# Early norms with a load for each operand and split statistics, values in all slots, K and Q by token halves, and a reordered SyncE list

### Which function is being tuned?

```python
def attn(x):                       # inside: q, k, v of shape (8, 16, 4096, 64)
    q, k, v = (heads(x @ W.T) for W in (Wq, Wk, Wv))   # heads: reshape + transpose
    # the reshapes and the einsums are over the axes as written in the reference:
    att = softmax(einsum('nqhd,nkhd->nhqk', q, k) / sqrt(64), axis=3)
    out = einsum('nhqk,nkhd->nqhd', att, v).reshape(N, S, D)
    return out @ Wo.T + bo

def ffn(x):
    def step(c, xt):
        ft = sigmoid(xt @ wf.T + c @ uf.T + bf)
        it = sigmoid(xt @ wi.T + c @ ui.T + bi)
        gt = tanh(xt @ wc.T + c @ uc.T + bc)
        return ft * c + it * gt
    c_final = scan(step, c0, x)
    return tanh(x @ wo.T + c_final @ uo.T + bo)

x = x + layernorm(attn(layernorm(x)))
x = x + layernorm(ffn(layernorm(x)))
```

### Which lines change?

The early norm loads its two operands separately, each by a semaphore of its own (`ez` at slot 6 of 8, three slots before its statistics at slot 1; `exr` at slot 1, four before its use at slot 5; before, both were issued at slot 1 and used from slot 3); `exl` gets memory of its own, where it shared that of `ez`. The statistics of a tile are taken in two halves, in two slots. V groups, which stood in the first slots of a block, are put in slots 0, 1, 4, 5, 8, 9, 12 and 13; K and Q of a block come by halves of its tokens, and the scores wait for a half of Q twice a block. In the last block that is projected (n = 6) the groups stay in V, K, Q order. Z goes behind the other group of its slot, the copies out of `ps_o` and the transposes of the input tiles move by one slot, and SyncE's list puts the values' loads first and the store of Z and the input's load last. Left out of the diff: the addresses of small tiles and the names of the semaphores.

```diff
@@ -25,33 +25,31 @@
             + [("Q", 0, i // 2, i % 2) for i in range(8)])
 
 
+def fill(n, i):
+
+    if n == NB - 1:
+        return ("F", 0, i // 3, i % 3)
+    if n == NB - 2:
+        if i < 8:
+            return ("V", n + 1, i // 2, i % 2)
+        return ("K" if i < 16 else "Q", n + 1, i % 4, i // 4 % 2)
+    tt, j = i // 6, i % 6
+    if j < 2:
+        return ("V", n + 1, tt, j)
+    return ("KQ"[tt % 2], n + 1, j - 2, tt // 2)
+
+
 def slot_groups(G):
 
     if G >= NG:
         return {128: [("Z", 7, 2, 0), ("Z", 7, 2, 1)],
                 130: [("Z", 7, 3, 0), ("Z", 7, 3, 1)]}.get(G, [])
     n, s = G // 16, G % 16
-    out = []
     zt, zh = s // 4, s % 4
-    if zh < 2:
-        if zt < 2:
-            if n > 0:
-                out.append(("Z", n - 1, 2 + zt, zh))
-        else:
-            out.append(("Z", n, zt - 2, zh))
-    if n < NB - 1:
-        first = (s // 4) * 6 + (0, 1, 2, 4)[zh]
-        for i in range(first, first + (1 if zh < 2 else 2)):
-            if i < 8:
-                out.append(("V", n + 1, i // 2, i % 2))
-            elif i < 16:
-                out.append(("K", n + 1, (i - 8) // 2, i % 2))
-            else:
-                out.append(("Q", n + 1, (i - 16) // 2, i % 2))
-    else:
-        first = (s // 4) * 6 + (0, 1, 2, 4)[zh]
-        for i in range(first, first + (1 if zh < 2 else 2)):
-            out.append(("F", 0, i // 3, i % 3))
+    first = zt * 6 + (0, 1, 2, 4)[zh]
+    out = [fill(n, i) for i in range(first, first + (1 if zh < 2 else 2))]
+    if zh < 2 and (zt >= 2 or n > 0):
+        out.append(("Z", n - 1, 2 + zt, zh) if zt < 2 else ("Z", n, zt - 2, zh))
     if n == 6 and s in MV_SLOTS:
         out.append(("M", 0, MV_SLOTS[s], 0))
     return out
@@ -139,7 +137,8 @@
     oP = region(12288)
     oBO = region(4096)
     oXR = region(8192)
-    oM = region(2048)
+    oM = region(1728)
+    oEXL = region(2048)
 
     wq, wk, wv, wo = (at(n, [128, 8192], BF16, o) for n, o in
                       (("wq", oWQ), ("wk", oWK), ("wv", oWV), ("wo", oWO)))
@@ -160,7 +159,7 @@
     bo_bc = at("bo_bc", [128, D], F32, oBO)
     ez = at("ez", [128, D], F32, oXR)
     exr = at("exr", [128, D], F32, oXR + 4096)
-    exl = at("exl", [128, D], BF16, oXR)
+    exl = at("exl", [128, D], BF16, oEXL)
     xrb = [at(f"xrb{i}", [128, D], F32, oP + 4096 * i) for i in range(2)]
     xln2 = [at(f"xln2_{i}", [128, D], BF16, oP + 8192 + 2048 * i) for i in range(2)]
     xl = ([at(f"xl{i}", [128, D], BF16, oXZ + 2048 * i) for i in range(4)]
...
@@ -330,9 +329,9 @@
 
         def scores(G):
             n = G // 16
-            if G % 16 == 0:
-                t.wait_ge(e_act, ACT_CNT[BN[("Q", n, 3, 1)]])
-                t.wait_ge(e_dve, DVE_CNT[BN[("Q", n, 3, 1)]])
+            if G % 8 == 0:
+                t.wait_ge(e_act, ACT_CNT[BN[("Q", n, 3, G % 16 // 8)]])
+                t.wait_ge(e_dve, DVE_CNT[BN[("Q", n, 3, G % 16 // 8)]])
             if G == 0:
                 t.wait_ge(d_c, 16 * 4)
             if G >= 2:
@@ -437,7 +436,7 @@
                 group(key)
             if G >= 3:
                 values(G - 3)
-            if n < 6 and s % 4 == 2:
+            if n < 6 and s % 4 == 3:
                 flip1((n + 2) * 4 + s // 4)
             if n == 6 and s in (2, 5, 8, 11):
                 flip2((2, 5, 8, 11).index(s))
@@ -508,7 +507,7 @@
 
 
     def vector(v):
-        def stats1(u):
+        def stats1a(u):
             r = u % 2
             xi = xhead[u % 4] if u < 8 else xin[r]
             if u < 8:
@@ -516,9 +515,17 @@
             else:
                 v.wait_ge(d_x[r], 16 * (u // 2 - 3))
             v.bn_stats(bst[r][:, 0:6], xi[:, 0:512])
+
+        def stats1b(u):
+            r = u % 2
+            xi = xhead[u % 4] if u < 8 else xin[r]
             v.bn_stats(bst[r][:, 6:12], xi[:, 512:1024]).then_inc(s_bs, 1)
             v.wait_ge(s_bs, u + 1)
             v.bn_aggr(mv[r][:], bst[r][:]).then_inc(s_bn, 1)
+
+        def stats1(u):
+            stats1a(u)
+            stats1b(u)
 
         def apply1(u):
             r = u % 2
@@ -583,36 +590,54 @@
                 v.wait_ge(s_pv, G - 1)
             v.transpose(pt[G % 2][:], pn[G % 2][:]).then_inc(s_tr, 1)
 
-        def post_stats(u):
+        def post_stats_a(u):
             r = u % 2
             z = ez if u < 8 else zb[r]
             if u < 8:
-                v.wait_ge(d_el, 32 * (u + 1))
+                v.wait_ge(d_ez, 16 * (u + 1))
             else:
                 v.wait_ge(d_lz[r], 32 * (u // 2 - 3))
             v.bn_stats(bst1[r][:, 0:6], z[:, 0:512])
+
+        def post_stats_b(u):
+            r = u % 2
+            z = ez if u < 8 else zb[r]
             v.bn_stats(bst1[r][:, 6:12], z[:, 512:1024]).then_inc(p_bs1, 1)
             v.wait_ge(p_bs1, u + 1)
             v.bn_aggr(mv1[r][:], bst1[r][:]).then_inc(p_bn1, 1)
 
+        def post_stats(u):
+            post_stats_a(u)
+            post_stats_b(u)
+
         def post_x1(u):
             r = u % 2
             v.wait_ge(p_n1, u + 1)
             v.tensor_tensor(xrb[r][:], xrb[r][:], zb[r][:], AL.add).then_inc(p_x1, 1)
 
-        def post_stats2(u):
+        def post_stats2_a(u):
             r = u % 2
             x1 = exr if u < 8 else xrb[r]
             v.wait_ge(p_x1, u + 1)
             v.bn_stats(bst2[r][:, 0:6], x1[:, 0:512])
+
+        def post_stats2_b(u):
+            r = u % 2
+            x1 = exr if u < 8 else xrb[r]
             v.bn_stats(bst2[r][:, 6:12], x1[:, 512:1024]).then_inc(p_bs2, 1)
             v.wait_ge(p_bs2, u + 1)
             v.bn_aggr(mv2[r][:], bst2[r][:]).then_inc(p_bn2, 1)
 
+        def post_stats2(u):
+            post_stats2_a(u)
+            post_stats2_b(u)
+
         def post_apply(u):
             r = u % 2
             v.wait_ge(p_r2, u + 1)
-            if u >= 10:
+            if 1 <= u < 8:
+                v.wait_ge(d_exl, 16 * u)
+            elif u >= 10:
                 v.wait_ge(p_t2, u - 1)
             elif u >= 8:
                 v.wait_ge(s_big, len(BIG))
@@ -684,24 +709,30 @@
                 rowmax(G)
             if 2 <= G <= NG + 1:
                 ptrans(G - 2)
+            if G % 4 == 0 and 4 <= G <= 96:
+                flip1_out(G // 4 + 7)
             for key in gs[1:]:
                 evict(key)
-            if G < NG and n < 6:
-                u = (n + 2) * 4 + s // 4
+            if n < 6:
+                u = G // 4 + 8
                 if s % 4 == 0:
-                    stats1(u)
+                    stats1a(u)
                 elif s % 4 == 1:
+                    stats1b(u)
+                elif s % 4 == 2:
                     apply1(u)
-                elif s % 4 == 3:
-                    flip1_out(u)
-            if 32 <= G < 96:
+            if 32 <= G <= 96:
                 e = (G - 32) // 8
-                if G % 8 == 3:
-                    post_stats(e)
+                if G % 8 == 0 and e > 0:
+                    post_apply(e - 1)
+                elif G % 8 == 1:
+                    post_stats_a(e)
+                elif G % 8 == 3:
+                    post_stats_b(e)
                 elif G % 8 == 6:
-                    post_stats2(e)
+                    post_stats2_a(e)
                 elif G % 8 == 7:
-                    post_apply(e)
+                    post_stats2_b(e)
             if n == 6 and s in (3, 6, 9, 12):
                 flip2_out(s // 3 - 1)
             if n == 7 and s in (1, 3, 5, 7):
@@ -840,7 +871,9 @@
                 evict(key)
             if 32 <= G < 96 and G % 8 == 4:
                 post_norm((G - 32) // 8)
-            if G >= 4 and G % 2 == 0:
+            if 5 <= G < 112 and G % 2 == 1:
+                oevict((G - 5) // 2)
+            elif G >= 112 and G % 2 == 0:
                 oevict((G - 4) // 2)
 
         for n in range(1, NB):
@@ -936,17 +969,18 @@
             n, s = G // 16, G % 16
             if 1 <= G <= NG:
                 normp(G - 1)
-            if G < NG and n < 6 and s % 4 == 1:
+            if n < 6 and s % 4 == 2:
                 rstd1((n + 2) * 4 + s // 4)
-            if 32 <= G < 96:
+            if 32 <= G <= 96:
                 e = (G - 32) // 8
                 if G % 8 == 4:
                     post_r1(e)
                 elif G % 8 == 5:
                     g.wait_ge(p_n1, e + 1)
+                    g.wait_ge(d_exr, 16 * (e + 1))
                     g.tensor_tensor(exr[:], exr[:], ez[:], AL.add).then_inc(p_x1, 1)
-                elif G % 8 == 7:
-                    post_r2(e)
+                elif G % 8 == 0 and e > 0:
+                    post_r2(e - 1)
             if G < 96 and G % 3 == 1:
                 precast(G // 3)
         for u in range(8, 32):
@@ -1018,13 +1052,17 @@
             s.wait_ge(d_pre[w], 64)
             s.dma_start(out=fwt[w][:], in_=fw_scr[w]).then_inc(d_fw[w], 16)
 
-        def early_load(u):
+        def early_z_load(u):
             s.wait_ge(d_zs[u % 2], 16 * (u // 2 + 1))
             if u >= 1:
-                s.wait_ge(d_exl, 16 * u)
```

(56 more changed lines are left out.)

### What does the profiler show before the change?

How to read it: one execution, slowest core, us unless ns; L and a number is a source line. 1 busy time by engine, 2 the same in 40 slices (tenths; PEclk the granted TensorE clock), 3 DMA queues, 4 the chain that set the end, 5 groups by cost and what they waited for, 6 DMA issues and landing times.

```text
span 1439.2 us, 25930 instructions; the slowest of 8 cores (1426.5 to 1439.2 us)
## 1 busy us (share of the span) xinstructions
PE 1318.3 (92%) x8256; PEld 739.5 (51%) x8256; DVE 823.0 (57%) x1447; ACT 562.3 (39%) x1570; POOL 423.3 (29%) x887
## 2 busy tenths in 40 slices
PE   3878998978798898999999999999999999999993
PEld 1646675755556475765444444444444444444441
DVE  3446785877768686567454554545445453226774
ACT  1226664555555555456322222222222222213664
POOL 4014443554444454233110010101101010002887
PEclk9989999999999999999999999999999999999997
DMA  9975777666676674872742222222222112019784
GB/s 195 167 121 124 140 137 159 154 120 178 147 183 138 157 177 126 289 268 82 259 137 88 88 88 74 88 84 93 103 86 91 45 59 73 1 29 336 265 291 190
DMA packets 126372, 202.52 MB, mean 141 GB/s; under 512 B 72704, under 2 KB 78848, under 8 KB 123136
## 3 DMA queue, kind: packets, MB, share of 16 engines
q1 hardware_dynamic: 110256, 175.71, 39.3%
q0 software_dynamic: 15984, 25.17, 13.1%
HBM read 158.91 MB, written 83.89 MB: 169 GB/s over the span
## 4 chain that ended last, share of the span: by engine, by line
PE 68%; DMA 15%; DVE 6%; issue 3%; POOL 3%; SPq 3%; ACT 1%; POOLq 0%; DVEq 0%; ACTq 0%
PE ps_s L413 10%; PE ps_s L425 10%; PE ps_big L425 10%; PE ps_big L413 10%; PE ps_big L300 6%; DMA exr<-xr 6%; PE ps_big L326 4%; PE ps_big L288 3%; PE ps_big L309 3%; PE ps_s L484 3%; PE ps_o L484 2%; DMA wv<-wvT 2%; DMA xl_scr<-exl 2%; PE ps_big L484 2%; SPq L1010 2%
## 5 line engine op out<-in xcount | busy, mean ns | idle before, releaser
L906 POOL TENSOR_SCALAR pn<-p,rl 128x128 bf16<-128x128 f32 x512 | 181.8, 371 | 353.2 <-DVE rl L573 352.7
L808 ACT ACTIVATE p<-ps_s,nm 128x128 f32<-128x128 f32 x512 | 181.5, 368 | 230.1 <-DVE nm L577 225.7
L288 PE MATMUL ps_big<-wv,xT 128*128 128x512 bf16 x512 | 133.2, 409 | 26.7 <-DVE zb L559 13.6
L300 PE MATMUL ps_big<-xT,wq 128*128 128x256 bf16 x1024 | 127.2, 280 | 17.2 <-DVE zb L559 14.2
L300 PE MATMUL ps_big<-xT,wk 128*128 128x256 bf16 x1024 | 123.4, 275 | 1.5 <-DMA wk<-wkT 0.7
L645 DVE SCALAR_TENSOR_TENSOR ti<-ti,tg 128x512 f32<-128x512 f32 x64 | 44.2, 690 | 140.6 <-ACT tg L857 140.6
L326 PE MATMUL ps_big<-wo,zT 128*128 128x512 bf16 x512 | 121.8, 382 | 0.8 <-ACT zT L819 0.8
L300 PEld LDWEIGHTS ps_big<-xT,wq 128*128 128x128 bf16 x1024 | 99.9, 100 | 31.6 <-issue 18.7
L300 PEld LDWEIGHTS ps_big<-xT,wk 128*128 128x128 bf16 x1024 | 98.7, 99 | 13.3 <-issue 1.9
L808 ACT ACTIVATION_READ_ACCUMULATOR p<-ps_s,nm 128x1 f32 x512 | 104.9, 205 | 0.0
L577 DVE TENSOR_REDUCE nm<-ps_s 128x4 f32<-128x512 f32 x128 | 87.8, 686 | 28.7 <-PE ps_s L345 27.4
(11 more groups left out here) (154 smaller groups left out, 2429.2 us busy)
## 6 DMA issues: line engine op xcount, KB each, us to landing
z_scr<-zb SPq DMA_DIRECT2D x32, 512.0 KB, 7.3
h<-x_scr SPq DMA_DIRECT2D x32, 512.0 KB, 6.6
out<-h SPq DMA_DIRECT2D x32, 512.0 KB, 3.5
xin<-x SPq DMA_DIRECT2D x28, 512.0 KB, 6.8
zb<-z_scr SPq DMA_DIRECT2D x24, 512.0 KB, 4.3
xrb<-xr SPq DMA_DIRECT2D x24, 512.0 KB, 3.5
x_scr<-xrb SPq DMA_DIRECT2D x24, 512.0 KB, 2.9
vst<-v_scr SPq DMA_DIRECT2D x64, 128.0 KB, 8.2
```

What stands on the lines that cost most here:

```text
L288: mm = t.matmul(bank[:], xT[n % 2][:, ft * 512 + i * 128:ft * 512 + (i + 1) * 128], wv[:, ft * D + half * 512:ft * D + half * 512 + 512], ...
L300: mm = t.matmul(bank[:, e * 256:(e + 1) * 256], w[:, ft * D + c * 128:ft * D + (c + 1) * 128], xT[n % 2][:, ft * 512 + half * 256:ft * 512 ...
L808: ex = a.activation(p32[G % 2][:, c], psS[G % 2][:, c], AF.Exp, bias=nm[G % 2][:, pk:pk + 1], accum_out=ls[G % 2][:, pk:pk + 1])
L906: op = g.tensor_scalar(pn[G % 2][:, c], p32[G % 2][:, c], rl[G % 2][:, pk:pk + 1], 1.0, AL.mult, AL.mult)
```

### What were the times without the change?

| | before |
|---|---|
| time, median of 3 | 1448.91 us |
| the profiled execution's own time | 1440.71 us |
| its span, slowest core (all: 1426.5 to 1439.2) | 1439.2 us |
| PE busy | 1318.3 us (92%) |
| DVE busy | 823.0 us (57%) |
| ACT busy | 562.3 us (39%) |
| POOL busy | 423.3 us (29%) |
| DMA moved | 202.52 MB |
| chain that ended last, by engine | PE 68%, DMA 15%, DVE 6%, issue 3%, POOL 3%, SPq 3% |

### What was expected?

TensorE's pace was the floor, with VectorE's late loads holding it above that. Four blocks gain 50 us at 4.25 us a slot, 3 us are lost elsewhere: 1449 - 47 = 1402 us, 8 times in 10 between 1388 and 1426.

### Did it help?

The changed kernel takes 1378.63 us (median; 1375.51 to 1401.26), against 1448.82 us for the kernel before on the same chip. The profiled execution took 1375.51 us; that of before took 1440.71 us, which is 8 us under the median of its kernel, so the two traces explain 65 of the 70 us.

The account below looks back on a forecast made before the run.

Parts of the forecast that it names:

- What bounds the stage: Attention stage: TensorE bounds it at 4.04 us a slot only where nothing holds its neighbours up; early norms make 5.0 to 5.1.
- The forecast's ceiling of 63 us: Four blocks with early norms: at TensorE's pace 259 us instead of about 322, so at most 63 us gained.
- 4.25 us a slot: Four blocks with early norms: the pace taken after the change, 272 us in all, a gain of 50 us.
- 60 us a block: VectorE's list in the early-norm blocks: its work of about 60 us a block was to stay.
- Losses that were forecast: Whole kernel: 3 us lost to late landings and the later copies out of ps_o.
- The DMA share: Blocks with early norms: DMA's share was to go from 0.7 to about 0.85, and landings to grow.
- The four blocks had been put at 322 us: Early-norm blocks before the change: about 4 x 80.5 = 322 us.
- The stages counted as unchanged: Stages outside the four blocks: they keep their work, and nothing was counted for them.
- The forecast's rival: Tighter slots: early loads, x1 store and SyncE's list collide, about 1470 us; slower by over 1% had chance 0.03.
- the forecast's 93%: VectorE in the four blocks: its work would fill 93% of 64.6 us, so its list still holds TensorE now and then.

### Why was the prediction wrong: right cause, too small a gain?

**The main cause.** The kernel before lost its time in the four blocks (of 16 slots each) that have early norms, 324.1 us against 259.3 after. VectorE's strictly ordered list stood 50.8 us in waits for a pair of loads, `ez` and `exr`, that SyncE's strictly ordered list had issued late, 7.0 us after the start of their slot in the mean: they stood behind an input load that waits for VectorE's own normalizations (139.5 us of SyncE's waits in these blocks) and behind stores of V and Z that wait for ScalarE and VectorE (29.0 and 9.7 us). With SyncE's list alone reordered the kernel took 1401.6 us instead of 1450.6, and VectorE's wait fell to 8.1 us; with the loads alone taken apart and issued earlier it took 1408.5 us instead of 1450.2, and the wait was gone. Each of these parts alone gives more than half of the 70 us, so the parts overlap and their gains don't add. The 23 to 30 us that each of them leaves come only with the slots' new contents: with the whole change but the early norm's old loads and places put back the kernel took 1387.8 us, and with the whole change but the input norm in halves 1394.7 us.

**What bounds the stage: right.** The forecast was that VectorE's wait for the early loads holds TensorE, that the wait would go, and that TensorE's own pace, 4.04 us a slot, is the floor. All of it was seen. (The stretch that this pace was read from, 130 to 235 us, holds slots 8 to 33 and not 6 to 31; its 104 score matmuls give the same pace.) Of the 64.8 us, 49 were TensorE's idle time (324.1 us less 274.8 busy, against 259.3 less 259.1), and 16 were matmuls that ran longer, 274.8 us of them against 259.1: after its waits the clock was granted at half, 1.2 instead of 2.4 GHz, for some us, and without waits it stays at 1.00 throughout. TensorE's timeline of the kernel before, from 240 to 262 us, shows eight matmuls of the same line before a wait of 6 us and behind it:

```profile
242.60 1.89 PE L288 MATMUL ps_big<-wv,xT 128*128 128x512 bf16 x8
...
252.73 3.57 PE L288 MATMUL ps_big<-wv,xT 128*128 128x512 bf16 x8 [6.07 <-DVE zb L559]
```

The mean granted clock of these blocks was 0.94 to 0.98. The forecast's ceiling of 63 us included this, since its floor was taken from a stretch at full clock.

**The step that failed: 4.25 us a slot.** The forecast kept VectorE's work at 60 us a block, 93% of what TensorE takes for one, and put 0.2 us a slot on TensorE's pace for it, 272 us in 64 slots. Measured are 4.05 us a slot, 259.3 us, with no wait of TensorE. The two inputs of that step stood differently.

First, that the work stays at 60 us was wrong; it fell to 56.3 us, 87%. Eight times in the kernel before, VectorE's normalization of an input tile starts while GpSimd adds `ez` to `exr`, and then takes 2.7 us instead of 0.8. VectorE's and GpSimd's timelines of the kernel before show it, and those of the changed kernel below them the same sum, with the normalization no longer in its slot:

```profile
258.21 2.69 DVE L529 TENSOR_SCALAR xln<-xin,mv,rstd 128x1024 bf16<-128x1024 f32 x1 [1.03 <-POOL rstd L898]
...
258.00 2.35 POOL L947 TENSOR_TENSOR exr<-exr,ez 128x1024 f32<-128x1024 f32 x1
```

```profile
273.58 2.35 POOL L981 TENSOR_TENSOR exr<-exr,ez 128x1024 f32<-128x1024 f32 x1
...
274.43 0.69 DVE L566 TENSOR_TENSOR zb<-ps_big,bo_bc 128x512 f32<-128x512 f32 x1 [0.42 <-PE ps_big L325]
275.04 0.68 DVE L522 BATCH_NORM_STATS2 bst<-xin 128x6 f32<-128x512 f32 x1
```

The normalization ends 0.55 us after GpSimd's sum and so is charged all of it; in the changed kernel it never takes more than 1.04 us. Eight times 1.9 us is 15 us, just what VectorE's busy time in the four blocks fell by (240.2 to 225.3). The forecast read "about 60 us" from the profile without asking whether each operation took its own time. The Trainium skill, "SBUF — State Buffer", section "SBUF: two separate sides", says that VectorE and GpSimd share a port pair that the first to start holds for its whole instruction, and that on VectorE's side this concerns operations in a two-port mode or with two SBUF inputs. The traces agree as far as they show it: the normalization (one input tile, from SBUF) waits out the sum, while the statistics, and the sum for `zb` with one input in PSUM, take 0.68 and 0.69 us beside it. In which mode the normalization runs no trace here says.

Second, the forecast had a list so full hold TensorE. That is seen in one run, though not shown to be the fill alone. With the input norm put back as before in the changed kernel, VectorE is busy 59.8 us a block, and the slots take 4.29 us, almost the forecast figure, 1394.7 us in all. But in the same run VectorE waits 13.3 us for GpSimd's `rstd` (0.5 in the changed kernel), and all of TensorE's 13.9 us of waits are for `zT`, ScalarE's copy out of `ps_o`, which the change had moved to one slot before its use. The kernel before with SyncE's list alone reordered has as much work for VectorE, 60.1 us a block, and the copy a slot earlier, and TensorE never waits for `zT` in it.

**Losses that were forecast and did not come: 3 us.** Later landings and the later copies out of `ps_o` were to cost 3 us. The DMA share did rise as forecast, from about 0.7 to 0.82 to 0.95, but in the four blocks TensorE waited for nothing. The moved copies cost nothing that the changed kernel's trace shows, but they left less room: in each of the four runs that keep the later copy and undo another part, TensorE waits for `zT` (8.0 to 13.9 us in the four blocks), and in the three kernels with the copy a slot earlier never.

**What was not in the sum.** The forecast started from the median of 1448.9 us and summed from a trace that took 1440.7; after, the two lie 3 us apart (1378.6 and 1375.5). That is 5 us. The four blocks had been put at 322 us and took 324.1: 2 us. The stages counted as unchanged did shift, 6.1 us earlier at the start of block 1 and 6.5 us given back in blocks 6 and 7, about half of it in TensorE's idle time (it waits 3.9 us each for two loads of the recurrence's weights; 1.8, 1.7 and 1.3 for three before), the rest in matmuls that ran longer (135.6 us against 132.3, at a clock of 0.95 to 0.96 against 0.98 to 1.00). So 1378.6 against 1402 is: 13 us from 4.25 against 4.05 us a slot, 3 of losses that didn't come, 5 from the base and 2 from the reading of the four blocks.

**The other side.** The forecast's rival, that the loads, the x1 store and SyncE's list collide in the tighter slots (1470 us), didn't occur; VectorE never waits for the early loads in the changed kernel. But it named the right engine: what SyncE's list does decides. The forecast put the late pair down to its issue only two slots ahead and hardly used the reordering of SyncE's list, though alone it is worth 50 us.

**What stays open.** How the 16 us of the halved input norm divide between fewer collisions with GpSimd, the waits for `rstd` and more even slots wasn't separated; in that run's trace 6 to 7 of the 15 us lost in the four blocks come in slots that no slow normalization precedes. No run puts the copies out of `ps_o` back to their old slot, so whether the forecast's 93% would have held TensorE with them isn't known. The worth of the order of V, K and Q isn't settled by time (0.9555 with the old order, 0.949 without, intervals overlapping); only the returned waits for the stores of V were seen, in one trace. Why block 1 starts 6 us earlier wasn't traced; with V, K and Q in their old order it starts as early.

### What carries over to other kernels?

When an engine waits for a DMA, look first at the issuing engine's list: which waits stand in front of the issue, and does the engine that is starved feed them? Moving an issue ahead of such waits gave 50 us here without touching a computation. When one stall is removed by several changes at once, undo them singly as well as doing them singly, since each alone may remove most of it. To forecast how close a stage comes to its floor, look for operations whose mean time hides a few long ones, and for the copies that stand just before their use: a list whose mean fill leaves room can still come late there.

### What did the runs show of the hardware that was not expected?

- An operation of VectorE that takes 0.8 us alone took 2.7 us beside a GpSimd sum of 2.35 us, while VectorE's statistics and its operation with an input in PSUM ran beside the same sum at their usual 0.68 and 0.69 us.
- At a DMA share of 0.93 to 0.95 (196 to 201 GB/s) no engine in the path to TensorE waited for a landing in blocks 3 and 4; `exr` landed in 6.3 us in the median, quicker than the 10.3 us of the kernel before at a share of 0.7, where its load is issued right behind that of `ez`, an input load and one or two stores.
- The waits cost twice: 49 us idle in the four blocks of the kernel before, and some 16 us more in matmuls, part of which ran at the half clock granted after them (eight that take 1.89 us took 3.57 behind a wait of 6 us).
